# Odd chunks of the adjacency matrix loaded from ScalarE's DMA queue in a one-core graph layer

### What is the reference?

```python
h = jnp.maximum(_layernorm(x, axis=-1), 0.0)        # x: 8192 x 128, float32
neigh = adj @ h                                     # adj: 8192 x 8192, float32
W_self, W_neigh = W[:, :128], W[:, 128:]            # W: 128 x 256
out = x + h @ W_self.T + neigh @ W_neigh.T + b
```

### Which lines change?

SyncE keeps the halves of chunk 0, all even chunks and every other load. ScalarE issues the halves of chunk 1 as its first instructions, chunk 3 after its cast of the first half, chunk 5 after its cast of chunk 2, and from then on chunk c+3 after its cast of each even chunk c. The condition on `lo_ready` and the semaphores are the same as before.

```diff
         @block.sync
             load_x(0)
-            for n in range(2 * HALVED):
+            for n in range(2):
                 half = slice(n % 2 * CHUNK // 2, (n % 2 + 1) * CHUNK // 2)
                 sp.dma_start(raw[:, n // 2, half], adj[n // 2, :, half]).then_inc(half_loaded[n], 16)
             for c in range(HALVED, CHUNKS):
                 if c in X_AT:
                     load_x(X_AT[c])
-                load_chunk(c)
+                if c % 2 == 0:
+                    load_chunk(c)
...
         @block.scalar
         def _(act):
+            def load_half(n):
+                half = slice(n % 2 * CHUNK // 2, (n % 2 + 1) * CHUNK // 2)
+                act.dma_start(raw[:, n // 2, half], adj[n // 2, :, half]).then_inc(half_loaded[n], 16)
+
+            def load_chunk(c):
+                if c >= RAW:
+                    act.wait_ge(lo_ready, count(c - RAW))
+                act.dma_start(raw[:, c % RAW, :], adj[c, :, :]).then_inc(raw_loaded[c % RAW], 16)
...
+            load_half(2)
+            load_half(3)
             root(0)
             split_half(0)
+            load_chunk(3)
             act.wait_ge(norm_ready, 1)
...
             split_half(3)
             split_hi(2)
+            load_chunk(5)
             for t in range(2, PER):
                 mm = normal(h[:, 0, t, :], t)
...
             for c in range(HALVED + 1, CHUNKS):
                 split_hi(c)
+                if c % 2 == 0 and c + 3 < CHUNKS:
+                    load_chunk(c + 3)
                 for i in range(1, len(BATCHES)):
```

### Where does the old version spend its time?

One profiled execution on the slowest core, in us unless ns is written; L12 is line 12 of the kernel. 1 busy time (PEld: TensorE's weight loads), 2 busy tenths in 40 slices (PEclk: granted clock), 3 DMA queues, 4 the chain that ended last, 5 costly groups with the idle time before them and its releaser, 6 DMA issues.

```text
span 737.0 us, 8338 instructions
## 1 busy us (share of the span) xinstructions
PE 728.3 (99%) x3185; PEld 597.4 (81%) x3185; DVE 673.5 (91%) x556; ACT 541.8 (74%) x385; POOL 57.3 (8%) x35
## 2 busy tenths in 40 slices
PE   7999999999999999999999999999999999999998
PEld 5777888888888888888888888888888888888886
DVE  6999999999999999988899999999999999999985
ACT  6787788887778888777777666676666766677763
POOL 0000000000000000001020220212201121011200
PEclk9999999999999999999999999999999999999999
DMA  8999999999999999997999999999999999999991
GB/s 330 420 422 379 402 387 418 385 406 413 362 421 390 408 397 387 380 402 321 421 415 393 397 396 382 384 392 396 389 382 403 374 365 401 373 386 397 384 391 47
DMA packets 43207, 281.83 MB, mean 382 GB/s; under 512 B 5312, under 2 KB 5824, under 8 KB 10656
## 3 DMA queue, kind: packets, MB, share of 16 engines
q1 hardware_dynamic: 41968, 277.37, 95.2%
q0 software_dynamic: 1200, 3.93, 1.3%
HBM read 277.02 MB, written 4.26 MB: 382 GB/s over the span
## 4 chain that ended last, share of the span: by engine, by line
PE 92%; DVE 3%; DMA 2%; ACT 1%; issue 0%; SPq 0%; ACTq 0%
PE bank L469 30%; PE bank L460 30%; PE bank L463 30%; DMA raw<-adj_in 2%; DVE a_lo L323 2%; ACT a_hi L243 1%; PE bank L497 0%; PE bank L481 0%; PE bank L499 0%; PE bank L480 0%; PE bank L498 0%; PE bank L482 0%; ACT a_hi L237 0%; ACT h L251 0%; DVE h_lo L370 0%
## 5 line engine op out<-in xcount | busy, mean ns | idle before, releaser
L323 DVE TENSOR_TENSOR a_lo<-raw,a_hi 128x2048 fp32r<-128x2048 f32 x254 | 584.4, 2314 | 46.9 <-PE bank L469 31.2
L243 ACT CAST a_hi<-raw 128x2048 fp32r<-128x2048 f32 x254 | 484.8, 1915 | 169.7 <-PE bank L469 140.8
L469 PE MATMUL bank<-a_lo,h_hi 128*128 128x512 f32 x1020 | 274.0, 391 | 1.3 <-DVE a_lo L323 1.0
L460 PE MATMUL bank<-a_hi,h_hi 128*128 128x512 f32 x1016 | 272.0, 390 | 1.1 <-ACT a_hi L243 1.0
L463 PE MATMUL bank<-a_hi,h_lo 128*128 128x512 f32 x1016 | 271.7, 389 | 0.0
L469 PEld LDWEIGHTS bank<-a_lo,h_hi 128*128 128x128 f32 x1020 | 190.7, 188 | 44.4 <-DVE a_lo L323 5.2
L460 PEld LDWEIGHTS bank<-a_hi,h_hi 128*128 128x128 f32 x1016 | 190.5, 188 | 41.5 <-issue 1.9
L463 PEld LDWEIGHTS bank<-a_hi,h_lo 128*128 128x128 f32 x1016 | 190.8, 188 | 39.6
L223 POOL PARTITION_BROADCAST base<-base x16 | 48.7, 3042 | 452.8 <-DMA base<-norms 341.7
L251 ACT ACTIVATE h<-base,shift,rstd 128x128 f32<-128x128 f32 x64 | 26.6, 485 | 0.0
L230 POOL DMA_DIRECT2D out<-strip_sb x15 | 8.5, 566 | 199.6 <-DVE strip_sb L401 199.6
(11 more groups left out here) (54 smaller groups left out, 110.6 us busy)
## 6 DMA issues: line engine op xcount, KB each, us to landing
raw<-adj_in SPq DMA_DIRECT2D x254, 1024.0 KB, 7.5
strip_sb<-x_t_in SPq DMA_DIRECT2D x16, 256.0 KB, 7.7
out<-strip_sb POOLq DMA_DIRECT2D x15, 256.0 KB, 6.8
base<-x_in SPq DMA_DIRECT2D x6, 512.0 KB, 8.2
raw<-adj_in SPq DMA_DIRECT2D x4, 512.0 KB, 7.0
base<-x_in SPq DMA_DIRECT2D x4, 256.0 KB, 8.4
base<-norms SPq DMA_DIRECT2D x16, 4.0 KB
out<-strip_sb SPq DMA_DIRECT2D x2, 128.0 KB, 1.7
```

What stands on the lines that cost most here:

```text
L243: nc.scalar.copy(a_hi[:, c % HI, :], raw[:, c % RAW, :]).then_inc(hi_ready, 1)
L323: nc.vector.tensor_tensor(a_lo[:, c % LO, :], raw[:, c % RAW, :], a_hi[:, c % HI, :].bitcast(F32), ALU.subtract).then_inc(lo_ready, 1)
L460: nc.tensor.matmul(bank[:], h_hi[:, tile, :], a_hi[:, c % HI, n * BANK:(n + 1) * BANK], start=first, stop=False)
L469: mm = nc.tensor.matmul(bank[:], h_hi[:, tile, :], a_lo[:, c % LO, n * BANK:(n + 1) * BANK], start=False, stop=last)
```

### What were the times without the change?

| measure | value |
|---|---|
| time, median of 3 runs | 738.76 us (737.78 to 739.13) |
| profiled execution, its own time | 738.99 us |
| profiled execution, span | 737.0 us |
| granted TensorE clock, mean | 0.999 |
| TensorE matmul busy | 728.3 us (99%) |
| VectorE busy | 673.5 us (91%) |
| ScalarE busy | 541.8 us (74%) |
| moved by DMA | 281.83 MB, 382 GB/s over the span |
| chain that ended last | TensorE 92%, VectorE 3%, DMA 2%, ScalarE 1% |

### Did it help?

The kernel now needs 1.0% more time.

The changed kernel takes 745.19 us (median of 4 runs, 744.42 to 750.83) against 738.94 us for the kernel before beside it (737.78 to 739.43). The ratio is 1.0103, with a 95% interval of 1.0079 to 1.0127: about 1% slower. The profiled execution took 744.42 us and its span is 742.4 us, 5.4 us more than before.

A forecast was written before the change was run, and what follows sets the result against it. TensorE was taken to bound the steady part, with loads keeping pace closely. 738.8 us plus 1 for the loop, 4 for normalised groups and 1 for the start gave about 745 us, range 736 to 766.

The forecast's parts named there:

- TensorE sets the pace, and the loads hardly keep up: Steady part: twelve matmuls take TensorE 2.71 us per chunk without pause; loads run at 387 GB/s, DMA engines busy 0.97 to 1.00.
- An odd load leaves about 2.3 us later, because its issue stands behind ScalarE's cast: Odd loads: load c+3 also waits behind ScalarE's 1.92 us cast of chunk c, so it leaves about 2.3 us later.
- A loop of an odd load, its cast, the next cast and the issue of the odd load four chunks on: Steady part: loop of 11.7 us at today's landings against 10.8 us of TensorE; with shorter landings just fits, costing 1 us.
- Landings did not shorten to 6.7 us: Load landings: claimed to shorten from 7.5 us to 6.7 us because fewer loads would be outstanding.
- Fifteen normalised groups on ScalarE, each to stall TensorE by 0.3 us: First half: a 2.56 us ScalarE group every eight chunks; fifteen may each stall TensorE by 0.3 us, 4 us together.
- The start, where the second chunk's halves compete with the first's: Start of the kernel: TensorE already starved, and the second chunk's halves compete with the first's, for about 1 us more.
- The way to a faster kernel, two queues that fill the start sooner: Rival: start fills sooner and buffered chunks absorb later landings, giving 736.5 us; chance of faster by over 0.2%: 0.18.

### Why the prediction's time was right and its reason only in part

The main cause of the slowdown, 738.94 to 745.19 us, is that odd and even chunks went through different queues, so that the DMA engines served two chunks at once and the one that was wanted first landed late. The packets of one chunk were spread over 4.8 us (median of chunks 12 to 127) instead of 3.0, and overlapped those of the next chunk for 2.0 us instead of 0.3. It is not that ScalarE issues the odd ones. With every chunk issued by ScalarE in one queue the kernel took 738.54 us. With the two queues kept and ScalarE's issues moved ahead of its casts, so that none left late, it took 745.83 us, though ScalarE then waited for VectorE ahead of casts; with the odd chunks from GpSimd's queue, where nothing stands behind ScalarE, it took 750.33 us. That it is the order of the chunks, and not two busy queues as such, is what chunks cut in halves show: 743.01 us from one queue in order and 743.24 us with one half of each chunk in either queue. One queue with later chunks let in between took 775.42 us; that run also sent half of each even chunk late, so it points the same way and is no price.

The Trainium skill, in "DMA: Bandwidth & Descriptors", section "Queues, rings and completion order", says that each DMA engine takes turns between the queues it has work for, packet by packet. The trace agrees that chunks of two queues are served side by side, by the 4.8 us above and by the landings: the middle 90% of the gaps between them went from 2.44 to 3.87 us before to 1.23 to 4.27 in the change. Whether what that section calls a packet is one 8 KB packet of the profile, no run here shows.

The late landings show in what ScalarE's casts waited for from 45 to 365 us, the half where the time was lost (us in total, times, longest; first the changed kernel, then the kernel before):

```profile
ACT a_hi L255 <- DMA raw<-adj_in: 53.5, 43, 3.6
```

```profile
ACT a_hi L243 <- DMA raw<-adj_in: 18.4, 18, 2.2
```

Point by point:

- *TensorE sets the pace, and the loads hardly keep up.* Right. In the second half TensorE kept 0.226 us per matmul, 1458 in 330 us against 1457 before. But 2.71 us per chunk holds for the first half alone (2.72 in the trace of the kernel before): in the second, 84 of these matmuls belong to the output strips, and a chunk lasts 2.89 us, so the loads have 6% more time. How thin the margin is showed when one queue sent its chunks as halves in order: packets took 2 x 168.5 = 337 ns per 8 KB instead of 325, and the kernel 743.01 us.
- *An odd load leaves about 2.3 us later, because its issue stands behind ScalarE's cast.* This is the step that failed. ScalarE's sequencer did not wait for the running cast: a load was issued at 220.02 us beside a cast that ran from 220.01 for 1.92 us. In the median an odd load of chunks 12 to 127 left 0.03 us after its buffer was free, as before; 17 of 58 were over 0.3 us late, behind ScalarE's earlier waits and work. In one queue such lateness costs nothing: held back on SyncE's queue, with 24 of 58 late, the kernel took 739.33 us. In two queues it is not shown to be free: in the loss at chunks 79 to 81 the awaited load had left 1.62 us late, and then took 10.19 us.
- *A loop of an odd load, its cast, the next cast and the issue of the odd load four chunks on, which only just fits: 1 us.* It stands on the failed step. Landings did not shorten to 6.7 us, as the prediction argued; from 45 to 365 us their median grew from 7.5 to 7.9.
- *Fifteen normalised groups on ScalarE, each to stall TensorE by 0.3 us: 4 us.* The place was right and the size near, in part by luck: 4.7 us (21 matmuls of 1405) went in the half where ScalarE normalises, none in the other, but four of the fifteen groups cost 3.7 us (over the four chunks behind each) and the rest little, and 1.1 us went at chunks 125 to 128, where no group is normalised. What TensorE waited for there, directly or through ScalarE and VectorE, were late landings: from 45 to 365 us casts waited 53.5 us for loads, 18.4 before. The normalised group matters because a cast that starts late and then has 2.5 us of other ScalarE work behind it cannot catch up before TensorE wants the next one; at chunks 55 to 57 and 79 to 81 this cost 1.4 and 1.5 us. In the second half chunks are mixed as much, 4.9 us from first packet to last, yet casts end 3.3 us (median) ahead of TensorE's use, as before the change; in the first half it is 2.6 instead of 3.3. The runs do not separate the two reasons for that, no groups on ScalarE and 2.89 us for a chunk.
- *The start, where the second chunk's halves compete with the first's: 1 us.* Right in kind, half in size: 0.5 us by chunk 12. The first half of the first chunk landed at 8.11 us instead of 5.26, and the first x batch at 4.84 instead of 3.69, with the second chunk's halves now issued from 0.73 us on; ScalarE's first cast, and behind it the first operand of TensorE, waited for that half.
- *The way to a faster kernel, two queues that fill the start sooner.* It did not come: TensorE's first real matmul started at 9.62 us instead of 7.22.

What stays open: in the first half the packets were slower too, 332 ns in the mean with two chunk queues against 325 to 329 with one, though the kernel before has 335 in its second half and loses nothing there. The runs do not share out the 6 us between this, the late issues and the later turn of the wanted chunk. Slower packets alone do not explain it: halves in order had the slower packets (337 ns) and lost 4.1 us, less than the change with 332.

### What carries over to other kernels?

When buffers are consumed in a fixed order and loads hardly keep up, keep them in one queue, or give each queue a share of every buffer (743.24 us against 743.01 for the same halves in one queue); odd and even buffers in two queues move the same bytes but land out of step, here for 1% of the time. Ask of a second queue which issue cost it takes off the critical path: SyncE's 0.33 us per 1 MB load was never on it. And a time that comes out as forecast proves no mechanism: this one did, at 745 us, and the step that it set out from, late issue of every odd load, was wrong.

### What did the runs show of the hardware?

- ScalarE issues a DMA beside its running cast: one issue started at 220.02 us, while a cast ran from 220.01 to 221.93. Moving all 251 loads from chunk 5 on to it cost no time (738.54 us).
- A load of 64 partitions took about twice as long per byte: a steady 220 GB/s with the DMA engines always busy, and 604 ns (median, 50 to 500 us) for an 8 KB packet that takes 309 in loads of 128 partitions. Two such loads, for either half of the partitions from two queues, reached 252 GB/s over the span. The Trainium skill, in "SBUF — State Buffer", section "Can I just issue two DMAs to hit both halves?", says that they serialize; these runs agree in the main, 252 GB/s from two queues against 220 from one.
- At the start of the changed kernel TensorE stood idle for 3.4 us behind its warm-up matmuls, and its granted clock was 0.50, the level of 1.2 GHz, from 10 to 15 us, where the kernel before kept 1.00. Two matmuls took 1.22 us at first instead of 0.73. By chunk 12 the whole delay was 0.48 us. The windows rows, first the changed kernel's:

```profile
10.00:15.00 5.00, 5.00 (x12) 3.57 (x12) 4.61 (x7) 4.77 (x6) 0.00 (x0) 0.50 1.01 426
```

```profile
10.00:15.00 5.00, 4.27 (x17) 2.55 (x15) 3.56 (x6) 3.39 (x5) 0.00 (x0) 1.00 1.02 422
```
